# Graph attention with residual and layer norm on one core: another load order, peaks turned elsewhere, masks and results on other engines

## The chip, the cores and the metric

The kernel runs on one core of a Trainium2 chip. The metric is the time of one execution on the device in microseconds (us). TensorE (PE) multiplies matrices, VectorE (DVE), ScalarE (ACT) and GpSimd (POOL) do the element-wise work, SyncE (SP) and ScalarE start transfers (DMA), each on a queue of its own. Engines run side by side and are held together by semaphores only. SBUF is the core's memory, PSUM the memory into which TensorE writes (eight banks here: `ps_u[0..3]` and `ps_s[0..3]`, each 128 x 512 f32).

## The reference

512 target nodes `x` (512 x 128), 512 neighbours `h` (512 x 128), an adjacency matrix `adj` (512 x 512, int32, about 3% ones), 8 heads of 16 channels, f32. The edge types are the adjacency itself, so every edge that counts has type 1:

```python
msg = h_neigh[None] + E[edge_types]
q = (h_target @ Wq.T + bq).reshape(Bt, H, DH)
k = (msg @ Wk.T + bk).reshape(Bt, Bn, H, DH)
v = (msg @ Wv.T + bv).reshape(Bt, Bn, H, DH)
scores = jnp.einsum('bhd,bnhd->bhn', q, k) / np.sqrt(DH)
scores = jnp.where(adjacency[:, None, :] == 0, -1e9, scores)
attn = jax.nn.softmax(scores, axis=-1)       # and 0 where masked
out = jnp.einsum('bhn,bnhd->bhd', attn, v).reshape(Bt, d) @ Wo.T + bo
return _layernorm(x + out)                   # no scale, no shift
```

## The kernel before, in words

**Tiling.** The 8 heads are two groups (q = 0, 1) of four, each head on a strip of 32 partitions: 16 channels, and in row 16 of the strip a place where the peak of the row is carried. The 512 targets are four tiles of 128. A *macro* m (0 to 7) is one tile (m // 2) with one group of heads (m % 2); a macro has four *units* g, one for each head.

**Two passes for each macro.** First PE computes the scores with targets on the partitions (`unit`, L521, into `ps_u`). DVE adds the mask from `mask_max` and takes the maximum of each row (`unit_max`, L412), the *peak*. The peaks then go into the spare row of q: in macros 0, 1 and 7 by a turn on PE (`turn_peaks`, L550) and an add on DVE (`add_peaks`, L424), in the others by small DMAs from SP (L223). Then PE computes the scores again with neighbours on the partitions (`scores`, L594, into `ps_s`; in macro 7 partly into `ps_u`), with the peak already subtracted. ACT takes exp (L293). Masked entries are made zero in one of three ways, by head: PE puts the mask into the bank before the scores (`mask_scores`, L578), POOL multiplies the probabilities by the adjacency (L260, heads in `POOL_HEADS`), or DVE takes the minimum with mask + BIG (L431, heads in `DVE_HEADS`). `values` (L614) multiplies with v and a column of ones, which gives the sum and its denominator. `copy_o` brings that to SBUF.

**Order.** It is written out by hand for each engine. In PE's loop over p from 2 to 7 (L706 to L720), the units of macro p, the scores of macro p - 2 and the values of macro p - 3 lie side by side. Exps go through the heads in the order 2, 3, 0, 1 (`HEADS`).

**The start** (L664 to L705). PE warms up with six products of zeros. The loads come in parts: SP issues the first part of qin (first q weights, biases, 128 columns of x), the second part of kin (half of h), adj tile 0, half of the transposed adjacency `adj_t`, and the rest; ACT issues the first part of kin, its third part (second k weights), the second part of qin (384 columns of x and, behind them, the second q weights), vin and bv. PE then does the k and q products of group 0, macro 0's units, the q product of group 1 for tile 0 (`project_q(1, ...)`, L680), the k products of group 1, the q product of group 0 for the other tiles, and macro 1's units in two pairs, between which stand the q product of group 1 for the other tiles and the turn of macro 0's peaks. The product of msg and the v weights (L703) follows, then the masks of macro 0.

**The end** (L721 to L738). With `PARTS`, the four target tiles are three parts: tiles 0 and 1, tile 2, tile 3. For each part the sums are turned (`turn_o`, L625), divided by their denominators on DVE (`normalise`, L440 and L443), turned back (`turn_back`, L637), copied (`copy_back`), added to x + bo (`residual`, L642) and multiplied with the output weights (`project`, L660). Layer norm is: statistics (L463, L466) on DVE, the root on ACT (`deviation`, L355), the reciprocal (L471) and the result (`finish`, L475) on DVE. SP stores each part when its results are there. Part 0 goes through all this while the last macros' values are still being computed.

Of the kernel before, what the change touches and what calls it, by code (L numbers as in the profile page):

```python
# [10 lines left out]
ALU = mybir.AluOpType  # L11
ACT = mybir.ActivationFunctionType

P = 128
BT = BN = 512
# [12 lines left out]
WARM = 6  # L28
# [6 lines left out]
KW0, KB, KE, KH, KW1 = 0, P, P + 2, P + 4, P + 4 + BN  # L35
KIN = KW1 + P
HALF = BN // 2

QW0, QB, QBO, QX, QW1 = 0, P, P + 2, P + 3, P + 3 + BT
QIN = QW1 + P  # L40
# [10 lines left out]
POOL_HEADS = [[3, 1], [3, 0], [2, 3], [2, 3], [2, 3], [2, 3, 1], [2], [2]]  # L51
DVE_HEADS = [[], [1], [1], [1], [1], [], [], []]
# [10 lines left out]
def attention_kernel(nc, kin, qin, vin, bv, adj, adj_t, out):  # L63
    with ExitStack() as ctx:
# [47 lines left out]
        rstd = sb("rstd", [P, BT // P, 1])  # L112
        y_sb = sb("y_sb", [P, BT // P, D])
# [29 lines left out]
        y_ready, y_out = sem("y_ready"), sem("y_out")  # L143
# [5 lines left out]
        w_q = [qin_sb[:, QW0:QW0 + P], qin_sb[:, QW1:QW1 + P]]  # L149
# [36 lines left out]
        back_bank = [ps_u[1], ps_u[1], ps_s[3]]  # L186
        out_bank = [slot(LASTM), ps_s[0], ps_s[2]]
# [10 lines left out]
        def _(sp):  # L198
# [12 lines left out]
            load_adj(0)  # L211
# [15 lines left out]
            for tiles in PARTS:  # L227
                sp.wait_ge(y_ready, tiles.stop)
                sp.dma_start(out_v[:, tiles.start:tiles.stop, :],
                             y_sb[:, tiles.start:tiles.stop, :]).then_inc(y_out, 16)  # L230
# [36 lines left out]
        def _(act):  # L267
            act.dma_start(kin_sb[:, 0:KH + HALF], kin[:, 0:KH + HALF]).then_inc(kin_in[0], 16)
            act.dma_start(kin_sb[:, KW1:KIN], kin[:, KW1:KIN]).then_inc(kin_in[2], 16)
            act.dma_start(qin_sb[:, QX + P:QIN], qin[:, QX + P:QIN]).then_inc(qin_in[1], 16)  # L270
# [46 lines left out]
            for n, cols in enumerate(halves):  # L317
# [5 lines left out]
                                 bias=q_bias(0)).then_inc(q_act, 1)  # L323
            act.wait_ge(q_proj, 4)
            nc.scalar.activation(q_sb[:, 1, P:BT], ps_s[2][:, 0:BT - P], ACT.Identity,
                                 bias=q_bias(1)).then_inc(q_act, 1)
            mask_for_max(1)
# [29 lines left out]

            copy_o(LASTM)
            deviation(0)
# [6 lines left out]
        def _(dve):  # L366
# [12 lines left out]
            nc.vector.tensor_scalar(k_less[:], kin_sb[:, KB:KB + 2], minus[:], None, ALU.subtract).then_inc(less_ready, 1)  # L379
            dve.wait_ge(less_ready, 1)  # L380
            dve.wait_ge(k_proj, 1)
            nc.vector.tensor_tensor(k_bias[:, 0:1], ps_s[0][:, 0:1], k_less[:, 0:1], ALU.add).then_inc(bias_ready, 1)
            dve.wait_ge(qin_in[0], 16)
            dve.wait_ge(q_proj, 1)
            nc.vector.tensor_scalar(q_sb[:, 0, 0:P], ps_s[2][:, 0:P], q_bias(0), None, ALU.add).then_inc(q_dve, 1)
# [4 lines left out]
            dve.wait_ge(adj_in[0], 16)  # L390
# [82 lines left out]
            def finish(i):  # L473
                dve.wait_ge(rstd_ready, part_of(i) + 1)
                nc.vector.tensor_scalar(y_sb[:, i, :], out_of(i), mean_var[:, i, 0:1], rstd[:, i, :],  # L475
                                        ALU.subtract, ALU.mult).then_inc(y_ready, 1)
# [295 lines left out]
```

## Time and profile before

| | |
|---|---|
| median of 3 runs | 52.37 us (52.26 to 52.46) |
| profiled execution | 52.51 us, of which the span from first to last instruction is 50.7 us |
| PE, DVE, ACT, POOL busy | 44.8, 32.5, 30.6, 23.6 us |
| DMA | 3.46 MB, most of it in the first 13 us |

Times in rows count from the span's start. A row of the chain of waits says what the last instruction hung on at that moment; a row of the timeline says what an engine did. `x` and a number is how many instructions a row holds together. A PE operation in f32 is two instructions. PEld are TensorE's weight loads, ACTq and SPq the issue of transfers.

### The profile page before, as it was taken

The numbers are of one execution on the slowest core, as the hardware profiler recorded it, in microseconds if no ns is written. First come the engines' busy times: TensorE is split into PE (matmuls) and PEld (weight loads), VectorE is DVE, ScalarE is ACT, GpSimd is POOL, SyncE is SP. The second block draws the span as 40 slices with busy tenths as digits, with TensorE's granted clock in tenths as the row PEclk, the third lists the DMA queues.
The fourth block names the chain that finished last, engine by engine and source line by source line (L and its number), as shares of the span: only waits on it lengthen the run. The fifth ranks groups of instructions, "written<-read, shape, count | busy, mean of one in ns | idle before, by whom it ended". The sixth has DMA issues, their size and how long they took to land.

```text
span 50.7 us, 1779 instructions
## 1 busy us (share of the span) xinstructions
PE 44.8 (88%) x689; PEld 32.7 (65%) x689; DVE 32.5 (64%) x114; ACT 30.6 (60%) x62; POOL 23.6 (46%) x26
## 2 busy tenths in 40 slices
PE   0999977999999999999999999999999989989200
PEld 0328827555769488699698786997566758757000
DVE  3511629955944998969989969999301062559840
ACT  0056802826143999969959959696249899144400
POOL 4700000086018396896948919939958290000000
PEclk9999999999999999999999999999999999999996
DMA  0498997995000011110010110100000000000311
GB/s 0 88 359 229 249 315 220 362 375 208 27 13 0 0 7 1 1 1 13 0 1 1 1 20 0 1 0 13 0 0 0 13 0 0 0 0 0 103 52 52
DMA packets 6087, 3.46 MB, mean 68 GB/s; under 512 B 3136, under 2 KB 5440, under 8 KB 6080
## 3 DMA queue, kind: packets, MB, share of 16 engines
q1 hardware_dynamic: 5360, 2.64, 19.3%
q10 hardware_dynamic: 720, 0.72, 4.4%
q8 instruction: 5, 0.08, 0.7%
q14 instruction: 2, 0.02, 0.1%
HBM read 3.08 MB, written 0.26 MB: 66 GB/s over the span
## 4 chain that ended last, share of the span: by engine, by line
PE 73%; DMA 12%; DVE 4%; ACT 3%; ACTq 2%; issue 1%
PE ps_s L594 21%; PE ps_u L521 13%; DMA qin_sb<-qin 12%; PE ps_u L614 10%; PE ps_s L578 6%; PE ps_s L614 4%; PE ps_s L518 4%; ACT probs L293 2%; PE ps_s L703 2%; PE ps_u L625 2%; PE ps_s L515 2%; DVE y_sb L475 2%; PE ps_u L550 2%; PE ps_u L578 1%; PE ps_u L637 1%
## 5 line engine op out<-in xcount | busy, mean ns | idle before, releaser
L412 DVE CUSTOM_DVE_ANT_0 masked<-ps_u,mask_max 128x512 bf16<-128x512 f32 x32 | 20.5, 687 | 3.5 <-PE ps_u L521 1.4
L260 POOL TENSOR_TENSOR probs<-probs,adj_t_sb 128x512 int32<-128x512 int32 x15 | 18.8, 1274 | 6.6 <-ACT probs L293 6.6
L521 PE MATMUL ps_u<-k_sb,q_sb 32*128 32x512 f32 (+1 forms) x80 | 16.4, 534 | 0.0
L293 ACT ACTIVATE probs<-ps_s 128x512 f32<-128x512 f32 x25 | 13.2, 599 | 4.9 <-PE ps_s L594 4.6
L594 PE MATMUL ps_s<-q_sb,k_sb 32*128 32x128 f32 x160 | 9.9, 281 | 0.0
L594 PEld LDWEIGHTS ps_s<-q_sb,k_sb 32*128 32x128 f32 x160 | 8.7, 186 | 0.4 <-issue 0.4
L521 PEld LDWEIGHTS ps_u<-k_sb,q_sb 32*128 32x128 f32 x80 | 5.9, 184 | 2.9 <-issue 2.1
L244 POOL TENSOR_SCALAR mask_t<-adj_t_sb 128x512 bf16<-128x512 int32 x1 | 1.9, 1930 | 8.0 <-DMA adj_t_sb<-adj_t 8.0
L614 PE MATMUL ps_u<-probs,v_ones 128*32 128x128 f32 x160 | 5.4, 276 | 0.0
L594 PE MATMUL ps_s<-qs,k_sb 32*128 32x128 f32 x72 | 5.2, 279 | 0.0
L594 PEld LDWEIGHTS ps_s<-qs,k_sb 32*128 32x128 f32 x72 | 4.6, 186 | 0.4 <-DVE qs L424 0.4
L614 PEld LDWEIGHTS ps_u<-probs,v_ones 128*32 128x32 f32 x160 | 4.1, 109 | 0.7 <-issue 0.2
L512 PE MATMUL ps_u<-zeros 128*128 128x512 bf16 x6 | 2.7, 630 | 1.2 <-DVE zeros L367 1.2
L518 PE MATMUL ps_s<-qin_sb 128*128 128x128 f32 (+1 forms) x8 | 2.8, 443 | 0.6 <-DMA qin_sb<-qin 0.6
L578 PE MATMUL ps_s<-mask_t,ident 128*128 128x512 bf16 x10 | 3.4, 385 | 0.0
L614 PE MATMUL ps_s<-probs,v_ones 128*32 128x128 f32 x96 | 3.2, 276 | 0.0
L275 ACT ACT_TABLE_LOAD x1 | 1.3, 1283 | 3.1 <-issue 3.1
L515 PE MATMUL ps_s<-kin_sb 128*128 128x256 f32 (+1 forms) x8 | 3.0, 482 | 0.0
L451 DVE TENSOR_SCALAR o_sb<-ps_s,guard 128x128 f32<-128x128 f32 x2 | 0.7, 350 | 3.3 <-PE ps_s L614 3.3
L431 DVE SCALAR_TENSOR_TENSOR probs<-mask_t,ps_s 128x512 f32<-128x512 bf16 x4 | 2.7, 685 | 0.1
L614 PEld LDWEIGHTS ps_s<-probs,v_ones 128*32 128x32 f32 x96 | 2.4, 109 | 0.4 <-ACT probs L293 0.2
L518 PEld LDWEIGHTS ps_s<-qin_sb 128*128 128x128 f32 x8 | 1.6, 225 | 1.6 <-DMA qin_sb<-qin 1.0
(84 smaller groups left out, 54.2 us busy)
## 6 DMA issues: line engine op xcount, KB each, us to landing
adj_sb<-adj SPq DMA_DIRECT2D x4, 256.0 KB, 8.4
adj_t_sb<-adj_t SPq DMA_DIRECT2D x2, 512.0 KB, 8.8
q_sb<-peak SPq DMA_DIRECT2D x20, 0.5 KB, 2.0
qin_sb<-qin ACTq DMA_DIRECT2D x1, 256.0 KB, 6.2
kin_sb<-kin ACTq DMA_DIRECT2D x1, 194.0 KB, 2.9
qin_sb<-qin SPq DMA_DIRECT2D x1, 129.5 KB, 2.7
kin_sb<-kin SPq DMA_DIRECT2D x1, 128.0 KB, 2.9
vin_sb<-vin ACTq DMA_DIRECT2D x1, 128.0 KB, 6.7
```

The lines of the kernel that those rows point to most:

```text
L244: nc.gpsimd.tensor_scalar(mask_t[:, :, tile(i)], adj_t_sb[:, :, tile(i)], 0.0, -BIG, ALU.is_equal, ALU.mult).then_inc(mask_t_ready[i], 1)
L260: nc.gpsimd.tensor_tensor(p, p, adj_t_sb[:, :, tile(m // 2)], ALU.mult).then_inc(pool_masked, 1)
L293: nc.scalar.activation(to, s, ACT.Exp, scale=SCALE).then_inc(exped, 1)
L412: nc.vector.tensor_tensor_reduce(masked[:, g, :], bank_of(m, g)[:], mask_max[:, m // 2, :], 1.0, FLOOR, ALU.add, ALU.max, to).then_inc(uni ...
L431: nc.vector.scalar_tensor_tensor(probs[:, m, g, :, :], mask_t[:, :, tile(m // 2)], BIG, s, ALU.add, ALU.min).then_inc(dve_masked, 1)
L512: nc.tensor.matmul(ps_u[0][:], zeros[:, 0:P], zeros[:], start=True, stop=True)
L515: nc.tensor.matmul(to, w_k[q], rhs, start=True, stop=True).then_inc(k_proj, 1)
L518: nc.tensor.matmul(to, w_q[q], x_t[:, cols], start=True, stop=True).then_inc(q_proj, 1)
L521: return nc.tensor.matmul(bank_of(m, g)[:, cols], q_sb[strip(g), m % 2, tile(m // 2)], k_sb[strip(g), m % 2, cols], start=True, stop=True)
L578: nc.tensor.matmul(score_bank(m, g)[:], ident[:], mask_t[:, :, tile(m // 2)], start=True, stop=False, skip_group_check=True)
L594: last = nc.tensor.matmul(score_bank(m, g)[:, tile(t)], k_sb[strip(g), q, tile(t)], shifted_q[strip(g), :], start=not by_pe(m, g), stop=Tr ...
L614: last = nc.tensor.matmul(sum_of(m)[strip(g), :], v_ones[:, t, QUAD * q + g, :], probs[:, m, g, t, :], start=(t == 0), stop=(t == NT - 1))
```

## The change

- `kin` gets the second q weights as its last 128 columns (so its third part is 128 KB), `qin` loses them (its second part is 192 KB).
- adj tile 0 is loaded in two halves, columns 0 to 255 by SP in the old place, columns 256 to 511 by ACT ahead of the second part of qin. Five warming products instead of six.
- PE starts with the q product of group 0, DVE with its add, ahead of the k product and bias. The q and k products of group 1 no longer wait for qin's second part; that wait stands behind them.
- Macro 0's peaks are turned between the two pairs of macro 1's units; the q product of group 1 for the other tiles comes behind the second pair and goes to `ps_s[0]` instead of `ps_s[2]`. ACT's mask for adj tile 1 comes ahead of the copy of that product.
- Macro 6's heads 2 and 3 are masked by POOL and heads 0 and 1 by DVE (before: 2 by POOL, the others by PE); macro 7's head 2 by POOL, head 0 by DVE, heads 3 and 1 by PE (before: 2 by POOL).
- `turn_back(0)` and `(1)` use the bank of the turned sums (`slot(LASTM)`), and part 0's output goes to `ps_u[1]`; the waits are exchanged accordingly.
- Results of tiles 0 and 1 are made on ACT, as scale times input plus offset; DVE computes the offset. The deviation of part 0 comes ahead of the last `copy_o` on ACT, its reciprocal ahead of `normalise(1)` on DVE. Each part has its own semaphore for the store.

```diff
 EPS = 1e-5
-WARM = 6
-KW0, KB, KE, KH, KW1 = 0, P, P + 2, P + 4, P + 4 + BN
-KIN = KW1 + P
+WARM = 5
+KW0, KB, KE, KH, KW1, QW1 = 0, P, P + 2, P + 4, P + 4 + BN, 2 * P + 4 + BN
+KIN = QW1 + P
...
-QW0, QB, QBO, QX, QW1 = 0, P, P + 2, P + 3, P + 3 + BT
-QIN = QW1 + P
+QW0, QB, QBO, QX = 0, P, P + 2, P + 3
+QIN = QX + BT
...
-POOL_HEADS = [[3, 1], [3, 0], [2, 3], [2, 3], [2, 3], [2, 3, 1], [2], [2]]
-DVE_HEADS = [[], [1], [1], [1], [1], [], [], []]
+POOL_HEADS = [[3, 1], [3, 0], [2, 3], [2, 3], [2, 3], [2, 3, 1], [2, 3], [2]]
+DVE_HEADS = [[], [1], [1], [1], [1], [], [0, 1], [0]]
...
         rstd = sb("rstd", [P, BT // P, 1])
...
         std_ready, rstd_ready = sem("std_ready"), sem("rstd_ready")
...
         w_k = [kin_sb[:, KW0:KW0 + P], kin_sb[:, KW1:KW1 + P]]
-        w_q = [qin_sb[:, QW0:QW0 + P], qin_sb[:, QW1:QW1 + P]]
+        w_q = [qin_sb[:, QW0:QW0 + P], kin_sb[:, QW1:QW1 + P]]
...
         turn_bank = [slot(LASTM), ps_u[0], ps_u[3]]
-        back_bank = [ps_u[1], ps_u[1], ps_s[3]]
-        out_bank = [slot(LASTM), ps_s[0], ps_s[2]]
+        back_bank = [slot(LASTM), slot(LASTM), ps_s[3]]
+        out_bank = [ps_u[1], ps_s[0], ps_s[2]]
...
             sp.dma_start(kin_sb[:, KH + HALF:KW1], kin[:, KH + HALF:KW1]).then_inc(kin_in[1], 16)
-            load_adj(0)
+            sp.dma_start(adj_sb[:, 0, halves[0]], adj_v[:, 0, halves[0]]).then_inc(adj_in[0], 16)
...
             out_v = out.rearrange("(i p) d -> p i d", p=P)
-            for tiles in PARTS:
-                sp.wait_ge(y_ready, tiles.stop)
+            for tiles, ready in zip(PARTS, y_ready):
+                sp.wait_ge(ready, len(tiles))
...
             act.dma_start(kin_sb[:, KW1:KIN], kin[:, KW1:KIN]).then_inc(kin_in[2], 16)
+            act.dma_start(adj_sb[:, 0, halves[1]], adj[0:P, halves[1]]).then_inc(adj_in[0], 16)
...
                                  bias=q_bias(0)).then_inc(q_act, 1)
+            mask_for_max(1)
             act.wait_ge(q_proj, 4)
-            nc.scalar.activation(q_sb[:, 1, P:BT], ps_s[2][:, 0:BT - P], ACT.Identity,
+            nc.scalar.activation(q_sb[:, 1, P:BT], ps_s[0][:, 0:BT - P], ACT.Identity,
                                  bias=q_bias(1)).then_inc(q_act, 1)
-            mask_for_max(1)
...
+            deviation(0)
             copy_o(LASTM)
-            deviation(0)
+            act.wait_ge(rstd_ready, 1)
+            act.wait_ge(off_ready, 1)
+            for i in PARTS[0]:
+                nc.scalar.activation(y_sb[:, i, :], out_of(i), ACT.Identity, bias=mean_off[:, i, :],
+                                     scale=rstd[:, i, :]).then_inc(y_ready[0], 1)
...
             nc.vector.tensor_scalar(k_less[:], kin_sb[:, KB:KB + 2], minus[:], None, ALU.subtract).then_inc(less_ready, 1)
+            dve.wait_ge(qin_in[0], 16)
+            dve.wait_ge(q_proj, 1)
+            nc.vector.tensor_scalar(q_sb[:, 0, 0:P], ps_s[2][:, 0:P], q_bias(0), None, ALU.add).then_inc(q_dve, 1)
...
             nc.vector.tensor_tensor(k_bias[:, 0:1], ps_s[0][:, 0:1], k_less[:, 0:1], ALU.add).then_inc(bias_ready, 1)
-            dve.wait_ge(qin_in[0], 16)
-            dve.wait_ge(q_proj, 1)
-            nc.vector.tensor_scalar(q_sb[:, 0, 0:P], ps_s[2][:, 0:P], q_bias(0), None, ALU.add).then_inc(q_dve, 1)
...
                                     ALU.add).then_inc(k_dve, 1)
-            dve.wait_ge(adj_in[0], 16)
+            dve.wait_ge(adj_in[0], 32)
...
                 nc.vector.tensor_scalar(y_sb[:, i, :], out_of(i), mean_var[:, i, 0:1], rstd[:, i, :],
-                                        ALU.subtract, ALU.mult).then_inc(y_ready, 1)
+                                        ALU.subtract, ALU.mult).then_inc(y_ready[part_of(i)], 1)
...
                     mask_probs(p - 2, g)
+            for g in DVE_HEADS[LASTM - 1]:
+                mask_probs(LASTM - 1, g)
...
             copy_back(0)
+            for g in DVE_HEADS[LASTM]:
+                mask_probs(LASTM, g)
...
             moments(0)
+            invert_deviation(0)
+            dve.wait_ge(rstd_ready, 1)
+            nc.vector.scalar_tensor_tensor(mean_off[:], mean_var[:, 0:2, 0:1], -1.0, rstd[:, 0:2, :], ALU.mult,
+                                           ALU.mult).then_inc(off_ready, 1)
...
             normalise(2)
-            invert_deviation(0)
-            finish(0)
-            finish(1)
...
                 else:
-                    pe.wait_ge([shifted, v_copied, q_act, q_act][g], [1, 1, 3, 2][g])
+                    pe.wait_ge([q_act, v_copied, q_act, q_act][g], [3, 1, 1, 2][g])
...
                     pe.wait_ge(unit_maxed[1], MACROS)
-                else:
-                    exp_done(LASTM - 1, [3, 0, 1][m - 5])
+                elif m == 5:
+                    exp_done(LASTM - 1, 3)
...
                     pe.wait_ge(unit_maxed[0], MACROS)
+                elif part == 1:
+                    pe.wait_ge(dve_masked, done_by(DVE_HEADS, LASTM))
                 else:
-                    exp_done(LASTM, [0, 1][part - 1])
+                    exp_done(LASTM, 1)
...
                 if part == 0:
-                    exp_done(LASTM, 3)
+                    pe.wait_ge(shifted, len(TURNED))
...
                 if part == 0:
-                    pe.wait_ge(shifted, len(TURNED))
+                    exp_done(LASTM, 3)
...
+            pe.wait_ge(qin_in[0], 16)
+            project_q(0, ps_s[2][:, 0:P], slice(0, P))
...
             project_k(0, ps_s[0][:, 0:HALF + 1], kin_sb[:, KH - 1:KH + HALF])
-            pe.wait_ge(qin_in[0], 16)
-            project_q(0, ps_s[2][:, 0:P], slice(0, P))
...
                 unit(0, g, halves[1]).then_inc(unit_scored[g], 1)
-            pe.wait_ge(qin_in[1], 16)
...
                 project_k(1, ps_s[n][:, 0:HALF], h_t[:, cols])
+            pe.wait_ge(qin_in[1], 16)
...
                 if pair[0] == 0:
-                    project_q(1, ps_s[2][:, 0:BT - P], slice(P, BT))
...
                     turn_peaks(0)
+            pe.wait_ge(shifted, 1)
+            project_q(1, ps_s[0][:, 0:BT - P], slice(P, BT))
...
         "kin": np.concatenate([w_k[:, 0], strips(np.asarray(L0_gnn_bk)).T, np.asarray(L0_gnn_E).T,
-                               np.asarray(L0_gnn_h_neigh).T, w_k[:, 1]], axis=1),
+                               np.asarray(L0_gnn_h_neigh).T, w_k[:, 1], w_q[:, 1]], axis=1),
         "qin": np.concatenate([w_q[:, 0], strips(np.asarray(L0_gnn_bq)).T, np.asarray(L0_gnn_bo).reshape(D, 1),
-                               x.T, w_q[:, 1]], axis=1),
+                               x.T], axis=1),
```

## Rows read from the trace of the kernel before

**Rows 1.** The page, part 1: busy time, share of the span, instructions.
```profile
PE 44.8 (88%) x689; PEld 32.7 (65%) x689; DVE 32.5 (64%) x114; ACT 30.6 (60%) x62; POOL 23.6 (46%) x26
```
**Rows 2.** The chain of waits in order of time: start, duration, what.
```profile
1.64 6.20 DMA qin_sb<-qin
...
9.24 0.65 PE ps_s L518 x2
9.88 1.06 PE ps_u L521 x8
...
14.30 0.43 PE ps_s L578 x2
...
35.62 0.75 PE ps_s L578 x3
...
37.84 0.75 PE ps_u L578 x3
...
39.71 1.09 ACT probs L293 x2
...
40.94 0.41 PE ps_u L637 x2
...
43.45 1.01 PE ps_s L614 x32
```
**Rows 3.** A stretch: us; busy PE, PEld, DVE, ACT, POOL; PEclk, DMA, GB/s.
```profile
7.20:7.90 0.70, 0.07 (x5) 0.02 (x1) 0.50 (x3) 0.00 (x0) 0.00 (x0) 1.00 0.84 287
```
**Rows 4.** DMA issues of 1.5 to 2.3: number, size, us to landing.
```profile
adj_sb<-adj SPq DMA_DIRECT2D x1, 256.0 KB, 5.7
...
adj_t_sb<-adj_t SPq DMA_DIRECT2D x1, 512.0 KB, 8.1
...
vin_sb<-vin ACTq DMA_DIRECT2D x1, 128.0 KB, 6.7
```
**Rows 5.** Timeline, issues of transfers: start, duration, line, what.
```profile
1.62 0.43 SPq L203 DMA_DIRECT2D adj_sb<-adj  x1
...
2.10 0.43 SPq L207 DMA_DIRECT2D adj_t_sb<-adj_t  x1
2.12 0.45 ACTq L271 DMA_DIRECT2D vin_sb<-vin  x1
```
**Rows 6.** Timeline, DVE, mask of tile 0 and last maximum of macro 0.
```profile
7.40 0.43 DVE L391 TENSOR_SCALAR mask_max<-adj_sb 128x512 bf16<-128x512 int32 x1 [0.91 <-DMA adj_sb<-adj]
...
10.31 0.08 DVE L412 DVE_READ_ACCUMULATOR2_ANT turn_peak<- 128x1 f32 x1
```
**Rows 7.** Timeline of the end, DVE, ACT and POOL.
```profile
33.76 3.73 POOL L260 TENSOR_TENSOR probs<-probs,adj_t_sb 128x512 int32<-128x512 int32 x3 [0.83 <-ACT probs L293]
...
37.50 2.81 ACT L293 ACTIVATE probs<-ps_s 128x512 f32<-128x512 f32 x5 [1.44 <-PE ps_s L594]
...
37.97 0.29 DVE L424 TENSOR_TENSOR qs<-ps_u,q_sb 128x128 f32<-128x128 f32 x1 [1.98 <-PE ps_u L550]
...
40.20 1.57 ACT L293 ACTIVATE probs<-ps_u 128x512 f32<-128x512 f32 x3
...
40.84 0.35 DVE L451 TENSOR_SCALAR o_sb<-ps_s,guard 128x128 f32<-128x128 f32 x1 [2.58 <-PE ps_s L614]
...
43.90 0.30 DVE L466 BATCH_NORM_AGGREGATE mean_var<-stats 128x2 f32<-128x6 f32 x2
...
44.52 0.37 ACT L297 ACTIVATE o_sb<-ps_s,guard 128x128 f32<-128x128 f32 x1 [1.23 <-PE ps_s L614]
...
45.96 0.73 DVE L475 TENSOR_SCALAR y_sb<-ps_u,mean_var,rstd 128x128 f32<-128x128 f32 x2
```
**Rows 8.** Groups by line and shape: count, busy us, mean ns, idle before.
```profile
L431 DVE SCALAR_TENSOR_TENSOR probs<-mask_t,ps_s 128x512 f32<-128x512 bf16 x4 | 2.7, 685 | 0.1
...
L379 DVE TENSOR_SCALAR k_less<-kin_sb,minus 128x2 f32<-128x2 f32 x1 | 0.2, 228 | 1.3 <-DMA kin_sb<-kin 1.3
```
**Rows 9.** Line 518, weight loads: ns shortest, median, longest; first and last start.
```profile
L518 PEld LDWEIGHTS ps_s<-qin_sb x8: 186/190/337, 4.3 to 11.0; 128*128 128x128 f32 x8
```

More of the change, by code:

```diff
@@ L112, in attention_kernel @@
         rstd = sb("rstd", [P, BT // P, 1])
+        mean_off = sb("mean_off", [P, 2, 1])
         y_sb = sb("y_sb", [P, BT // P, D])
@@ L142, in attention_kernel @@
         std_ready, rstd_ready = sem("std_ready"), sem("rstd_ready")
-        y_ready, y_out = sem("y_ready"), sem("y_out")
+        off_ready, y_out = sem("off_ready"), sem("y_out")
+        y_ready = [sem(f"y_ready{part}") for part in range(len(PARTS))]
         h_t = kin_sb[:, KH:KH + BN]
```

## The prediction, made before the changed kernel was run

> **What bounds the kernel now.** I read the shares of busy time first [rows 1]: TensorE (PE) is busy for 88% of the 50.7 us span, every other engine for under two thirds. Then the chain of waits in order of time [rows 2], since a share is only an average. From 7.88 to 39.7 the chain is PE and nothing else, so work that is taken off PE there, or a wait in front of it, counts in full. It leaves PE at two places. The first is the load of the second part of qin, from 1.64 to 7.84, behind which PE does nothing in 7.2 to 7.9 [rows 3]. The second is an exp at 39.71 to 40.80, which PE awaits before the turn at 40.94. From 44.46 on, the chain is a ladder of short steps through PE, VectorE (DVE), ScalarE (ACT) and a last store. So there are two terms: the load at the start, and the stretch from 35.6 to 44.5. What lies between them (14.3 to 35.6) has no edit in it, and moves as a whole with its start.
>
> **The start.** Three landings matter [rows 2, 4, 5]. Issue plus time to landing gives: adj tile 0 at 1.62 + 5.7 = 7.3 (the third transfer on SP's queue), the second part of qin at 1.64 + 6.2 = 7.8 (third on ACT's), vin at 2.12 + 6.7 = 8.8 (fourth on ACT's).
>
> *Loads.* The second q weights move out of qin into the last part of kin, which lands early. So the q product that waited until 7.88, and the two k products behind it (0.87), start when the units of macro 0 end, at about 7.2, and are over by 7.2 + 0.5 + 0.9 = 8.6. PE's next need is the rest of x (qin, now 192 KB instead of 256). Half of the adjacency tile goes in ahead of it on ACT's queue, so it is the fourth there, as vin is now, with the same 642 KB up to its end (194 + 128 + 128 + 192, against 194 + 64 + 256 + 128). I take vin's landing, 8.8. Then the wide q product (0.65, [rows 2]) and units of macro 1 start at 8.8 + 0.65 = 9.45, against 9.88: a gain of 0.43. Bounds: if the load landed as early as now (7.84), PE would go on from 8.6 to 9.25, a gain of 0.63; if it landed where adj_t's first half does (2.10 + 8.1 = 10.2) units would start at 10.85, a loss of 1.0.
>
> *Halved adjacency tile.* It lands with the later of its halves. SP's half is third with 128 KB less ahead and in it; ACT's half takes the third place, where 256 KB landed at 7.84. I take 7.4 for both, near 7.3, with ends 6.9 and 7.84. It has a second meaning now: the peaks of macro 0 are turned right behind the first four half-row products of macro 1, with no q product between. That turn needs the fourth maximum, which now comes 10.39 - 7.3 = 3.1 after the landing [rows 6], so at 10.5. PE arrives at 9.45 + 1.06 = 10.51. Both agree; at 7.84 the turn would start at 10.94.
>
> The Trainium skill (DMA: Bandwidth & Descriptors, "Issuing engines are not separate DMA queues") says that transfers started by several engines run on the same 16 DMA engines and only the issue time is saved, which speaks against a gain from giving half a tile to ACT's queue. The trace agrees so far that SP's and ACT's third transfers landed 0.5 us apart. By it the half would land at 7.84, as above.
>
> *Product order.* The wide second q product goes behind all of macro 1's units, on bank 0. Same two instructions, same path: zero. Its wait for the shifted q (turn end 10.9, add of 0.29 behind one more maximum, 11.5) is over before PE comes at 12.0. From there PE's work to the masks of macro 0 is as before: turn 0.36, units 1.06, q 0.84, values' product 1.09, so they start at 10.51 + 3.35 = 13.86, against 14.30. **Gain 0.44, I take 0.4**; ends 0.65 and -1.0. ACT's copy of that q product (0.58) lies beside the 1.09 of the values' product; uncovered it costs 0.6. ACT's mask for adj tile 1, moved ahead of it, finds ACT idle for 1.3 us there.
>
> *q product first, five warming products for six.* The first k product starts at 3.70, where the sixth warming product ends. Now the q product takes that place and the k product follows, 0.2 to 0.4 earlier or as late as now. DVE's add for q goes ahead of the k bias with it. ACT has one more DMA to issue (0.45, as its others), which pushes its table load and first activation to 5.1; it first needs to act at about 5.2. Whatever this brings or costs up to 0.35 is covered: PE is ready at 8.6 and waits for the load at 8.8 anyway (and at 7.88 today). Zero, ends +0.2 and -0.3; without the cover it is the same 0.3.
>
> **The end.** *Masks off PE.* Macro 6 loses its three mask products (0.75 in the chain from 35.62), one head going to GpSimd (POOL) and two to DVE. Macro 7 loses one of its three (0.25 of 0.75). There the saving is capped by the path turn, add on DVE (0.29, [rows 7]), weight load: from the turn's end at 37.84 the scores could begin at 38.52, against 38.59. So 0.75 + 0.07 = 0.82: scores of macro 7 run 37.77 to 38.87. ACT starts its eight exps when the scores of macro 6 are there, 0.75 earlier, at 36.75 instead of 37.50 [rows 7]; they took 4.27 in all (to 41.77), so they end at 41.0.
>
> *Who takes the masks.* A DVE mask is 0.685 [rows 8], a POOL one 1.25 (3.73 for three, [rows 7]). DVE has nothing else between the add and 40.8 today [rows 7]: its two masks of macro 6 follow the third and fourth exp, 38.4 to 39.8, before the copy of o5 (sums ready at 39.9). The one of macro 7 follows the seventh exp (40.55) and the copy-back: 40.8 to 41.5. POOL's three masks of macro 5 end at 37.49 [rows 7]; macro 6's two run 37.5 to 40.1, macro 7's one to 41.4. Without this cover each DVE mask costs 0.7, each POOL one 1.25.
>
> *The turn back.* Its bank is now the one of the turned sums, free since the add at 38.26, so the wait for exp at 40.94 goes. What is late next is POOL's second mask of macro 6 (40.1), for the values of that macro. PE: scores end 38.87, values of macro 5 (1.01) to 39.9, turn back to 40.25, values of macro 6 to 41.26, residual and projection (1.09) to 42.35, values of macro 7 to 43.36. The last is at 44.46 today [rows 2]. **Gain 1.10.** Bounds: 1.3 if PE's steps pack closer; 0.4 if masks or exps come late by one POOL mask's half (0.6).
>
> *ScalarE results.* Two results (0.73 of DVE, [rows 7]) go to ACT, where one of 128 x 128 takes 0.37; there ACT has room between the copy of o7 and the next copy-back (end of values + 0.46 to + 1.36). But DVE's reciprocal of the deviation and a new small operation (mean times reciprocal) now stand before the reciprocal of the sums. Aggregates end 0.75 after the projection, the root takes 0.28, the reciprocal 0.16; the new one I put at 0.2, near the 128 x 2 subtraction (0.23, [rows 8]), ends 0.1 and 0.69. With hops of 0.04, DVE comes free 0.50 behind the end of the values, instead of the 0.41 at which it starts the reciprocal of the sums. **Cost 0.1**, ends 0 and 0.5. Behind it wait the turn back of part 1, its copy on ACT and all of the last stores. The copy of o7, now behind the root on ACT, is 0.03 late. Moving the results off DVE brings nothing on the path: the last statistics wait for PE's projection. The per-part store semaphores change no order.
>
> **Sum.** 0.4 + 1.1 - 0.1 = 1.4. The profiled execution took 52.51 in all, 1.8 around its span of 50.7, and is 0.14 above the median of the runs. So 51.1 on its scale and 52.37 - 1.4 = 51.0 on the median's.
>
> **Rivals.**
> - *The end gains, the start does not* (51.4): the adjacency half on ACT's queue lands at 7.84 or the rest of x at 9.2, and the turn of the peaks, stripped of the product that hid it, gives the 0.4 back. For it: the turn's 3.1 behind the landing leaves no slack. Against: fewer bytes ahead. Chance 0.22.
> - *Masks become the bound at the end* (51.6): POOL takes 1.25 a mask with 0.15 of slack at 40.1, so a late exp passes straight to PE. Half a POOL mask late: 1.4 - 0.6. Chance 0.10.
> - *Slower: the rest of x lands late* (52.7). One mechanism: PE waits for it before the wide q product, and it stands behind one more transfer on its queue, among SP's 512 KB of adj_t. The start's gain of 0.4 turns into a loss of 1.0 at a landing of 10.2, which still leaves 52.4; slower begins beyond 10.2, and at 10.5 it is 52.7. Against: vin, in the same place, is at 8.8. Chance 0.04.
> - *The clock* (52.2). TensorE's first weight loads take 337 ns against 190 later [rows 9], as at the lower of its two levels (1.2 and 2.4 GHz), though the granted clock reads 1.00 [rows 3]. With one warming product less and a gap before the first load lands, the products and units up to 8.6 (about 3 us of PE) could stay at the lower level: up to 1.5 more, of which 0.2 is covered; 1.2 with what overlaps. The Trainium skill (TensorE: Matmul & The Clock Gate, "Part 1: The HAM clock gate") has the array start at half rate until it has been kept busy, counting time rather than matmuls, and warns that the moment varies from run to run. Here PE goes on working in the removed product's place. Chance 0.06.
> - *None of it* (52.4): an edit undoes the other. Chance 0.01.
>
> The forecast itself (start 0.1 to 0.65, end 0.8 to 1.2) has 0.57.
>
> **Numbers.** 51.0; range 50.5 to 51.9: below, the start's 0.65 with a packed end; above, masks late and no gain at the start. 0.5% is 0.26 us, about what a measurement of this kernel can tell. Faster by more: all of the forecast and the first two rivals and a part of the clock, 0.91; within: 0.05; slower: 0.04.
>
> **What would show it.** In the profile after: the q product of the second weights starts at 7.2, not 7.9; the wide one at about 8.8, right behind a landing of qin; the turn of the peaks at about 10.5, the masks of macro 0 at 13.9. No mask product of macro 6; scores of macro 7 about 1.2 earlier than 38.6; no wait for an exp at the turn back; the last values end about 42.9. The reciprocal of the sums starts 0.5 behind them. I am wrong if the start's waits for qin grow past 9.4, if PE waits for POOL or DVE before the values of macros 6 and 7, or if DVE's new operation is nearer 0.7.

## The result and the profile after

The changed kernel takes 50.56 us (median of 4 runs, 50.42 to 50.76) against 52.31: a ratio of 0.967 (95% interval 0.962 to 0.971). 51.0 was forecast, so 1.75 us were gained where 1.4 were expected. The two profiled executions lie 2.0 apart (50.50 and 52.51), more than the medians, and the experiments show why: the start scatters. An execution more than 1.5% above the fastest of its kernel counts as disturbed; the ratios, and the medians called undisturbed below, leave such executions out, among them the profiled ones of e2 (52.13) and e8 (52.79).

Busy time by engine, the page of the kernel after (before: [rows 1]). PE has 1.1 us less, DVE, ACT and POOL 1.0 to 1.1 more each:

```profile
PE 43.7 (90%) x684; PEld 32.7 (67%) x684; DVE 33.5 (69%) x116; ACT 31.6 (65%) x64; POOL 24.7 (51%) x27
```

The chain of waits after (before: [rows 2]), start, duration, what. The lines of the changed kernel are: L531 q products, L528 k products, L687 the product of the second k weights with the edge vector E ("e product", one column), L534 units, L563 turns of peaks, L720 the product of msg and the v weights (the values' product), L591 mask products, L607 scores, L627 values, L653 the turn back, L510 the new offset on DVE, L448 the reciprocal of the sums, L483 a result on DVE:

```profile
8.57 0.65 PE ps_s L531 x2
9.22 1.06 PE ps_u L534 x8
10.28 0.38 PE ps_s L563 x8
...
12.56 0.89 PE ps_s L720 x8
13.45 0.43 PE ps_s L591 x2
...
34.78 1.10 PE ps_s L607 x32
35.89 0.36 PE ps_u L563 x8
36.24 0.54 PE ps_u L591 x2
36.78 0.32 PE ps_s L607
...
37.90 1.01 PE ps_s L627 x32
38.91 0.37 PE ps_u L653 x2
39.28 1.06 PE ps_s L627 x32
...
42.74 0.16 DVE mean_off L510
42.90 0.16 DVE r_denom L448
...
46.33 0.41 DVE y_sb L483
```

The load of qin is gone from this chain, which now begins with the warming products on PE. The masks of macro 0 begin at 13.45 instead of 14.30. From there to the scores of macro 6, or to the mask products that stood before them, it is 21.33 against 21.32: nothing changed in the middle. From there the scores of macro 7 begin 2.00 later, where it was 38.59 - 35.62 = 2.97 before, and no exp stands ahead of the turn back.

Two stretches serve from here on: the *start*, up to the beginning of macro 0's masks, and the *rest*, from there to the end of the last result: 48.35 + 0.41 - 14.30 = 34.46 before, 46.33 + 0.41 - 13.45 = 33.29 after. So the profiled pair gained 0.85 at the start and 1.17 in the rest.

DMA issues after (before: [rows 4]): KB and us to landing. SP issued its half of the tile at 1.62, ACT its half at 1.64 and the rest of x at 2.12, so they landed at 4.9, 5.8 and 7.6:

```profile
adj_sb<-adj SPq DMA_DIRECT2D x1, 128.0 KB, 3.3
adj_sb<-adj ACTq DMA_DIRECT2D x1, 128.0 KB, 4.2
...
qin_sb<-qin ACTq DMA_DIRECT2D x1, 192.0 KB, 5.5
vin_sb<-vin ACTq DMA_DIRECT2D x1, 128.0 KB, 6.0
```

The timeline after: weight loads of the k products and the e product, the first maximum (L420), weight loads of the values' product, DVE's two masks of macro 6 (L439), POOL's second mask of macro 6 with the one of macro 7 behind it (L262), and weight loads of the values of macro 6:

```profile
3.80 1.41 PEld L528 LDWEIGHTS ps_s<-kin_sb 128*128 128x128 f32 x4
...
5.29 0.76 PEld L687 LDWEIGHTS ps_s<-kin_sb 128*128 128x128 f32 x2
...
7.45 0.69 DVE L420 CUSTOM_DVE_ANT_0 masked<-ps_u,mask_max 128x512 bf16<-128x512 f32 x1 [0.53 <-PE ps_u L534]
...
12.08 1.18 PEld L720 LDWEIGHTS ps_s<-vin_sb,msg 128*128 128x128 f32 x8
...
37.58 1.28 DVE L439 SCALAR_TENSOR_TENSOR probs<-mask_t,ps_s 128x512 f32<-128x512 bf16 x2 [0.91 <-ACT ps_s L296]
...
37.87 2.53 POOL L262 TENSOR_TENSOR probs<-probs,adj_t_sb 128x512 int32<-128x512 int32 x2
...
39.23 0.84 PEld L627 LDWEIGHTS ps_s<-probs,v_ones 128*32 128x32 f32 x32 [0.19 <-ACT probs L296]
```

The first maximum waits for PE, no longer for the tile. The four loads at 3.80 and the two at 5.29 take 350 to 380 ns each with what lies between them, as at TensorE's lower clock level; before, the e product's pair, at 5.52, took 0.41 together.

### The profile page after: what moved, and what is told of

The parts are those of the page before. It is cut to its first block, busy times and chain, and to the rows that moved or that the text cites. A ratio compares the mean times of both kernels' runs of the same rounds, so it can differ in the third digit from the quotient of the medians.

```text
span 48.7 us, 1777 instructions
## 1 busy us (share of the span) xinstructions
PE 43.7 (90%) x684; PEld 32.7 (67%) x684; DVE 33.5 (69%) x116; ACT 31.6 (65%) x64; POOL 24.7 (51%) x27
## 4 chain that ended last, share of the span: by engine, by line
PE 85%; DVE 7%; ACT 1%; issue 1%
PE ps_s L607 22%; PE ps_u L534 16%; PE ps_u L627 11%; PE ps_s L531 5%; PE ps_s L528 5%; PE ps_u L525 5%; PE ps_s L627 4%; PE ps_s L591 4%; PE ps_s L720 2%; DVE y_sb L483 2%; DVE stats L471 2%; PE ps_u L563 2%; PE ps_u L653 1%; PE ps_u L658 1%; PE ps_u L641 1%
## 5 line engine op out<-in xcount | busy, mean ns | idle before, releaser
L420 DVE CUSTOM_DVE_ANT_0 masked<-ps_u,mask_max 128x512 bf16<-128x512 f32 x32 | 20.4, 687 | 4.3 <-issue 2.0
L262 POOL TENSOR_TENSOR probs<-probs,adj_t_sb 128x512 int32<-128x512 int32 x16 | 20.0, 1273 | 4.9 <-ACT probs L296 4.9
L534 PE MATMUL ps_u<-k_sb,q_sb 32*128 32x512 f32 (+1 forms) x80 | 16.2, 532 | 0.0
L296 ACT ACTIVATE probs<-ps_s 128x512 f32<-128x512 f32 x23 | 12.2, 598 | 4.0 <-PE ps_s L607 3.9
L607 PE MATMUL ps_s<-q_sb,k_sb 32*128 32x128 f32 x160 | 9.9, 281 | 0.0
L607 PEld LDWEIGHTS ps_s<-q_sb,k_sb 32*128 32x128 f32 x160 | 8.7, 186 | 0.2 <-issue 0.2
L534 PEld LDWEIGHTS ps_u<-k_sb,q_sb 32*128 32x128 f32 x80 | 5.9, 184 | 2.8 <-issue 2.1
L627 PE MATMUL ps_u<-probs,v_ones 128*32 128x128 f32 x160 | 5.4, 276 | 0.0
L607 PE MATMUL ps_s<-qs,k_sb 32*128 32x128 f32 x72 | 5.2, 279 | 0.0
L607 PEld LDWEIGHTS ps_s<-qs,k_sb 32*128 32x128 f32 x72 | 4.6, 186 | 0.4 <-DVE qs L432 0.4
L439 DVE SCALAR_TENSOR_TENSOR probs<-mask_t,ps_s 128x512 f32<-128x512 bf16 x6 | 4.0, 684 | 1.0 <-ACT ps_s L296 0.9
L627 PEld LDWEIGHTS ps_u<-probs,v_ones 128*32 128x32 f32 x160 | 4.1, 109 | 0.7 <-issue 0.2
L296 ACT ACTIVATE ps_s<-ps_s 128x512 f32<-128x512 f32 x6 | 3.5, 605 | 0.0
L525 PE MATMUL ps_u<-zeros 128*128 128x512 bf16 x5 | 2.3, 628 | 1.2 <-DVE zeros L375 1.2
L627 PE MATMUL ps_s<-probs,v_ones 128*32 128x128 f32 x96 | 3.2, 275 | 0.0
L528 PE MATMUL ps_s<-kin_sb 128*128 128x256 f32 (+1 forms) x8 | 2.9, 507 | 0.0
L627 PEld LDWEIGHTS ps_s<-probs,v_ones 128*32 128x32 f32 x96 | 2.5, 109 | 0.4 <-ACT probs L296 0.2
L591 PE MATMUL ps_s<-mask_t,ident 128*128 128x512 bf16 x7 | 2.5, 387 | 0.0
L283 ACT ACTIVATE mask_max<-adj_sb 128x512 bf16<-128x512 int32 x3 | 1.9, 633 | 0.8 <-DMA adj_sb<-adj 0.8
L253 POOL TENSOR_TENSOR v_ones<-v_sb,bv_sb 128x512 f32<-128x512 f32 x1 | 1.3, 1268 | 2.2 <-ACT v_sb L332 2.2
```

The costliest lines, as they stand in the source:

```text
L262: nc.gpsimd.tensor_tensor(p, p, adj_t_sb[:, :, tile(m // 2)], ALU.mult).then_inc(pool_masked, 1)
L296: nc.scalar.activation(to, s, ACT.Exp, scale=SCALE).then_inc(exped, 1)
L420: nc.vector.tensor_tensor_reduce(masked[:, g, :], bank_of(m, g)[:], mask_max[:, m // 2, :], 1.0, FLOOR, ALU.add, ALU.max, to).then_inc(uni ...
L439: nc.vector.scalar_tensor_tensor(probs[:, m, g, :, :], mask_t[:, :, tile(m // 2)], BIG, s, ALU.add, ALU.min).then_inc(dve_masked, 1)
L525: nc.tensor.matmul(ps_u[0][:], zeros[:, 0:P], zeros[:], start=True, stop=True)
L528: nc.tensor.matmul(to, w_k[q], rhs, start=True, stop=True).then_inc(k_proj, 1)
```

## The experiments

The ratio is to the kernel before on the same chip. Since the start scatters by more than most edits bring, each kernel is also read by the chain of its one profiled execution, cut as above. The edits are shown shortened: waits, banks and array layouts that follow from them are left out.

| kernel | median of all, us | undisturbed | ratio (95%) | start | rest |
|---|---|---|---|---|---|
| before | 52.31 | 52.31 | | 14.30 | 34.46 |
| changed | 50.56 | 50.56 | 0.967 (0.962 to 0.971) | 13.45 | 33.29 |
| e1 whole tile | 50.67 | 50.67 | 0.970 (0.966 to 0.974) | 13.63 | 33.28 |
| e2 old masks | 52.01 | 51.41 | 0.982 (0.976 to 0.988) | 14.20 | 34.19 |
| e3 results on DVE | 50.90 | 50.90 | 0.972 (0.967 to 0.977) | 13.86 | 33.29 |
| e4 six warming products | 50.61 | 50.60 | 0.976 (0.970 to 0.982) | 13.09 | 33.28 |
| e5 old turn order | 51.17 | 51.07 | 0.975 (0.969 to 0.981) | 14.30 | 33.28 |
| e6 before, banks only | 51.90 | 51.88 | 0.997 (0.993 to 1.001) | 13.48 | 34.20 |
| e7 before, weights only | 51.69 | 51.57 | 0.991 (0.987 to 0.996) | 13.36 | 34.46 |
| e8 k product first | 51.15 | 51.11 | 0.982 (0.976 to 0.989) | 15.76 | 33.28 |
| e9 changed, again | 50.88 | 50.48 | 0.965 (0.958 to 0.971) | 13.65 | 33.30 |
| e10 gap filled | 50.87 | 50.87 | 0.976 (0.971 to 0.981) | 13.57 | 33.29 |
| e11 k first, six | 50.50 | 50.46 | 0.966 (0.962 to 0.971) | 13.38 | 33.29 |
| e12 seven | 50.88 | 50.80 | 0.977 (0.972 to 0.983) | 13.27 | 33.28 |

The kernel before, run beside e1, e2, e3 and e5, has an undisturbed median of 52.30; beside e4, e6, e7 and e8 it has 52.10, beside e9 to e12 52.12.

**e1.** The tile whole on SP's queue again.
```diff
-sp.dma_start(adj_sb[:, 0, halves[0]], ...); act.dma_start(adj_sb[:, 0, halves[1]], ...)
+load_adj(0)
```


> The changed kernel with adj tile 0 loaded whole by SP again (one part undone; 50.6 us is the time of the changed kernel). Theory (weights' move is what counts): the rest of x is 192 KB and third on ACT's queue again, lands at 7.6 or earlier; the tile lands at 7.3 as in the kernel before, the first maximum starts at 7.8 instead of 7.45, the turn of the peaks at 10.45 instead of 10.28, the masks of macro 0 at 13.6 instead of 13.45: 50.8. Rival (the halving counts): with the tile whole, both it and the rest of x land as late as before (7.3 and 7.8) or later and the turn waits for the maxima to 10.7 or beyond: 51.1 or more.

50.67 is near the theory's 50.8, but both landings came earlier than it took them. DMA issues of e1, the tile and the rest of x, issued at 1.62 and 1.64:
```profile
adj_sb<-adj SPq DMA_DIRECT2D x1, 256.0 KB, 5.0
...
qin_sb<-qin ACTq DMA_DIRECT2D x1, 192.0 KB, 5.2
```
The tile is there at 6.6 and its mask is made by 7.1; the first maximum begins at 7.62 and waits for PE, so no maximum waits for the tile. The start is 0.18 later, but the first use of qin, which waits for its first part, was at 3.58 instead of 3.42. The halving brought nothing here that can be told: in these two profiles it made the tile land 0.8 earlier (5.8 against 6.6) and the rest of x 0.8 later (7.6 against 6.8).

**e2.** The masks of macros 6 and 7 as before.
```diff
-POOL_HEADS = [..., [2, 3], [2]];  DVE_HEADS = [..., [0, 1], [0]]
+POOL_HEADS = [..., [2], [2]];     DVE_HEADS = [..., [], []]
```


> The changed kernel with macro 6's and 7's masks as before (macro 6: three products on PE, one head on POOL; macro 7: three on PE, one on POOL). Theory: scores of macro 7 begin 2.97 behind the end of the values of macro 4 instead of 2.00, all behind moves by 1.0: 51.5. Rival (the masks on DVE and POOL cost nearly what they save further on, since the copy of o5 and the values of macro 6 wait for them): 50.6 to 50.9.

The rest is 34.19, so the masks are worth 0.90 of it; the undisturbed medians give 51.41 - 50.56 = 0.85, and the theory's 51.5 holds. The start of this one profile is also 0.75 later than the changed kernel's; 0.58 of that is its slow units of macro 0 (below). The chain of e2:
```profile
14.20 0.43 PE ps_s L591 x2
...
35.52 0.75 PE ps_s L591 x3
...
37.73 0.75 PE ps_u L591 x3
...
40.60 0.37 PE ps_u L653 x2
...
47.98 0.41 DVE y_sb L483
```

**e3.** Results of tiles 0 and 1 on DVE.
```diff
-deviation(0); copy_o(LASTM); y_sb = Identity(out * rstd + mean_off) on ACT
+copy_o(LASTM); deviation(0); ... finish(0); finish(1) on DVE, behind normalise(2)
```


> The changed kernel with the results of tiles 0 and 1 on DVE, the deviation of part 0 behind the last copy of sums, and no offset operation. Theory: the ladder from the projection to the reciprocal of the sums (1.46 in the profile after, 1.42 before) gets 0.05 to 0.1 shorter, and the first statistics of part 1 wait for DVE's results by at most 0.06: 50.5 to 50.6, no difference that can be told. Rival (DVE's 0.8 of results held up the last parts): 50.9 or more.

The median, 50.90, is where the rival had it, but the ratio's interval overlaps the changed kernel's, and the rest is 33.29 in both. The results on ACT are worth nothing, and cost nothing. What is later in e3's profile is the start, 13.86 instead of 13.45, in code that was not edited: the rest of x landed at 8.69, and PE, done with the k products, waited for it (L525 is a q product here):

```profile
2.12 6.57 DMA qin_sb<-qin
8.69 0.04 issue
8.73 0.91 PE ps_s L525 x2
```

**e5.** The wide q product of group 1 between the pairs again, ahead of the turn, in its old bank, and ACT's copy of it ahead of ACT's mask.
```diff
+project_q(1, ps_s[2][:, 0:BT - P], slice(P, BT))
 turn_peaks(0)
...
-project_q(1, ps_s[0][:, 0:BT - P], slice(P, BT))
```


> The changed kernel with the wide q product of group 1 between the pairs of macro 1's units again, ahead of the turn, in its old bank, and ACT's copy ahead of its mask for adj tile 1. Theory (0.2 of the start's gain is the place of the long product: ahead of the values' product it hides four weight loads): masks of macro 0 start 0.2 later, at 13.65: 50.8. Rival (place means nothing, the 0.2 comes from elsewhere): 50.6.

The chain of e5, and from its timeline the weight loads of the values' product (L719 here):
```profile
9.88 1.06 PE ps_u L534 x8
10.95 0.84 PE ps_s L531 x2
...
13.21 1.09 PE ps_s L719 x8
14.30 0.43 PE ps_s L591 x2
```
```profile
13.14 0.97 PEld L719 LDWEIGHTS ps_s<-vin_sb,msg 128*128 128x128 f32 x8 [0.33 <-issue]
```
From macro 1's units to the masks it is 4.42, as before; changed, 13.45 - 9.22 = 4.23. In the changed kernel the values' product stands behind a long product, under which its first weight loads start (12.08, the product at 12.56), and takes 0.89; in e5 it stands behind short ones, its loads start at 13.14, the product at 13.21, and it takes 1.09. The place is worth 0.19, as the theory had it. The other 0.66 of e5's later start (macro 1's units at 9.88 instead of 9.22) is 0.11 of a later first load of qin and 0.55 of macro 0's slow units (1.70 instead of 1.15), see below; so the median of 51.07, above the 50.8 of the theory, is no measure of the place.

**e6.** Before, with the banks exchanged.
```diff
-back_bank = [ps_u[1], ps_u[1], ps_s[3]];  out_bank = [slot(LASTM), ps_s[0], ps_s[2]]
+back_bank = [slot(LASTM), slot(LASTM), ps_s[3]];  out_bank = [ps_u[1], ps_s[0], ps_s[2]]
```


> The kernel before (52.3) with one edit: banks of the turn back and of part 0's output exchanged, with their waits. Theory: PE no longer waits 0.24 for an exp ahead of the turn back, but then waits in front of the residual or the values of macro 6 for exps that end at 41.77 whatever PE does; values of macro 6 need the last exp of macro 6 (39.7) only, values of macro 7 start at 43.2: gain 0.2: 52.1. Rival (the wait is only moved): 52.3.

The rest is 34.20: 0.26 gone, which with e2's 0.90 makes 1.16 of the 1.17. The undisturbed median moved by 0.2, as the theory had it, but its ratio just reaches 1, so the time alone shows no gain. The start, in untouched code, was 13.48 instead of 14.30: in this execution the second part of qin landed 5.4 after its issue, not 6.2. The chain of e6:

```profile
1.65 5.38 DMA qin_sb<-qin
...
13.48 0.43 PE ps_s L578 x2
...
47.27 0.41 DVE y_sb L475
```

**e7.** Before, with the second q weights in kin and the wait behind the three products.
```diff
+project_q(1, ...); project_k(1, ...) x2
 pe.wait_ge(qin_in[1], 16)
-project_q(1, ...); project_k(1, ...) x2
```


> The kernel before (52.3) with one edit: the second q weights in the last part of kin, and PE's wait for the rest of x behind the three products that need the weights. Theory: PE's stand of 0.6 goes, the products start at 7.25, and macro 1's units at 9.25 instead of 9.88; the tile's landing at 7.3 to 7.4 is covered by the old order, where the turn comes behind the wide product: gain 0.6: 51.7. Rival (the tile and the k bias behind it hold up ACT's copies of k and the gain): units at 9.6, gain 0.3: 52.0.

The rest is unchanged. The undisturbed medians give this one move 52.10 - 51.57 = 0.53, near the theory's 0.6 and near all that the start gained in the medians (0.6, below); the ratio's interval is 0.2 to 0.7, so by time alone the rival's 0.3 is not excluded. The trace speaks for the theory: macro 1's units began at 8.94, where the theory had 9.25 and the rival 9.6. The chain of e7:

```profile
8.94 1.06 PE ps_u L521 x8
...
13.36 0.43 PE ps_s L578 x2
...
47.41 0.41 DVE y_sb L475
```

**e4, e8.** Six warming products; k product first with five.
```diff
-WARM = 5
+WARM = 6
```
```diff
-project_q(0, ps_s[2][:, 0:P], slice(0, P))      # and DVE's add for q
 project_k(0, ps_s[0][:, 0:HALF + 1], ...)       # and DVE's k bias
+project_q(0, ps_s[2][:, 0:P], slice(0, P))
```


> The changed kernel with six warming products instead of five. In the profile after, weight loads take 337 ns up to about 5.2 and the loads of the e product at 5.3 are slow too, while in the profile before they are at 190 ns by 5.5; the first units start at 6.06 against 5.94. Theory (one warming product less delays the clock's rise): loads are fast earlier, the first units start at 5.9 and the whole moves 0.1 to 0.2: 50.4. Rival (the rise comes at a moment of its own, whatever is in front): the q product starts 0.25 later, units start at 6.1 to 6.3: 50.6 to 50.8.

> The changed kernel with the k product ahead of the q product again, on PE and for DVE's bias and add. Theory (the bias chain k product, bias, copy on ACT decides when the first units start, and the q product stands in it): bias at 4.9 instead of 5.18, first units 0.1 to 0.3 earlier: 50.4. Rival (DVE's second half of k at 6.04 to 6.52 decides): units start earlier but their second half does not, 50.6.

Weight loads of e4 (the first fence) and e8: the last loads of the k products (e4) and those of the q product (e8), then in both the loads of the e product and of macro 0's units.
```profile
4.44 0.30 PEld L528 LDWEIGHTS ps_s<-kin_sb 128*128 128x128 f32 x2 [0.19 <-DMA kin_sb<-kin]
4.76 0.41 PEld L687 LDWEIGHTS ps_s<-kin_sb 128*128 128x128 f32 x2
5.74 0.77 PEld L534 LDWEIGHTS ps_u<-k_sb,q_sb 32*128 32x128 f32 x16 [0.57 <-issue]
```
```profile
4.48 0.76 PEld L531 LDWEIGHTS ps_s<-qin_sb 128*128 128x128 f32 x2
...
5.76 0.76 PEld L687 LDWEIGHTS ps_s<-kin_sb 128*128 128x128 f32 x2
6.54 1.37 PEld L534 LDWEIGHTS ps_u<-k_sb,q_sb 32*128 32x128 f32 x16
```
e4's loads are fast early and its start is the earliest of all, as its theory had it, but its median, 50.60, is the rival's and no better than the changed kernel's. e8 missed both its numbers (50.4 and 50.6). In its profiled execution all of macro 0's units and the three products behind them ran slowly (the k products 1.75 instead of 1.03), and the start was 2.3 later than the changed kernel's; its other executions took 50.61 to 51.23.

**e9 to e12**, on one chip: the changed kernel again; two small warming products more; k first with six; seven.
```diff
+for _ in range(2): matmul(ps_u[0][:, 0:P], zeros[:, 0:P], zeros[:, 0:P])   # e10
```


> The changed kernel itself, to stand beside the next three on one chip. From the eight runs so far: from the start of macro 0's masks to the end of the span it is 35.25 whatever the start did, so only the start moves. With five warming products the first weight load of about 190 ns or less in f32 came at 5.6 to 10.7 in six profiles, with six at 3.9 to 5.1 in four. Theory: it will be behind 5.4 here too, and the masks of macro 0 at 13.4 or later: 50.6. Rival (chance): it lies anywhere between 3.9 and 7.

> The changed kernel with two more warming products of 128 columns behind the five of 512, which fill about 0.2 of the stand between 3.3 and the first load's landing and delay nothing. Theory A (the stand of TensorE after the warming products is what puts the clock's rise off): fast loads before 5.2, masks of macro 0 at 13.1, 0.3 to 0.4 less than the changed kernel. Theory B (the amount of warming work counts, 0.2 is only half a product): between the changed kernel and six products: 0.1 to 0.2 less. Rival (chance): no difference.

> The changed kernel with k product first and six warming products. With five, the order k first left a stand of 0.6 behind the warming products, and the clock rose at about 10.7 in its profile (units of macro 0 took 2.09 instead of 1.15 to 1.3), median 51.15. Theory: with six the rise comes before 5.2 in this order too, so the order costs or brings at most 0.1 beside six products with q first, and it is 0.4 to 0.6 faster than with five: 50.5 to 50.7. Rival (the order itself is slow): 51.0 or more.

> The changed kernel with seven warming products: the q product can start at 4.1 only instead of 3.4 to 3.6. Theory (clock): fast loads from about 4.1 to 4.6 on, so q and k products take 1.6 instead of 2.5 and the first units start at 6.0 as in the changed kernel, but at full speed: masks of macro 0 at 13.2 to 13.4, 0 to 0.2 faster than the changed kernel, and less scatter. Rival: the 0.6 delay is paid in full: 50.9 or more.

The two weight loads of the e product are a mark that every profile has. With six or seven warming products (before, e4, e6, e7, e11, e12) they took 0.41 together in 6 of 6 profiles, where they began between 4.76 and 5.52. With five (changed, e1, e2, e3, e5, e8, e9) or e10's they began between 5.29 and 5.76 and took 0.57 to 0.76 in 7 of 8; in e9 the rise had come, at 5.58. In e2, e5 and e8 macro 0's units were slow too (1.36 to 1.38 for their loads, at most 0.77 else). The marks of e9 and of e11, whose order is e8's:
```profile
4.08 1.41 PEld L528 LDWEIGHTS ps_s<-kin_sb 128*128 128x128 f32 x4
5.58 0.41 PEld L687 LDWEIGHTS ps_s<-kin_sb 128*128 128x128 f32 x2
```
```profile
5.16 0.41 PEld L687 LDWEIGHTS ps_s<-kin_sb 128*128 128x128 f32 x2
```
So with one warming product less TensorE's clock rises later in most profiles. e9 came as its theory had it (fast loads behind 5.4, masks at 13.4 or later). The filled gap did not mend the rise in e10's one profile (0.73 at 5.31), and brought no time: its rival holds.

What this costs in time depends on the order. With the k product first, six warming products beat five: 50.46 against 51.11, with ratios of 0.966 and 0.982 whose intervals lie apart, and e11's theory holds. That the later rise of the clock makes this 0.65 is argued: e8's profile shows it, but no profile shows one of its usual executions. With the q product first, no more than five helped: six, seven and the filled gap (50.60, 50.80, 50.87; over all executions 50.61, 50.88, 50.87) are no faster than the changed kernel (50.56 and 50.48; over all 50.56 and 50.88). e12's masks began at 13.27, as its theory had them, but the time that it forecast (up to 0.2 less) did not come. Why q first loses nothing at five is open. No version was shown to beat the changed kernel.

## Why the prediction was right, point by point

**The middle and the sum's form.** Right: the rest does not depend on the start. It is 33.28 to 33.30 in all ten executions with the new end, whose starts lay between 13.09 and 15.76.

**The start (0.4 forecast).** The direction was right, the size in part luck. In the medians it is 1.75 - 1.17 = 0.6, with e7's 0.53 behind it; in the profiled pair it is 0.85, beyond the end of 0.65 that I had given. The terms were off:

- The rest of x landed at 7.6, not 8.8: its place on the queue was taken from vin's row, and one row does not give a landing. The same transfer at the same place landed 5.4 to 6.6 behind its issue in ten profiles (changed, e2 to e5, e8 to e12). In the changed kernel's profile PE could use it from 8.2 on, when the wide product's weight loads start under the k products. It was there by then, so PE went on without a stand at 8.57, which was the bound that I gave as 0.63, and it measured 0.66. In e3, e10 and e11 it landed at 8.2 to 8.7, and PE waited for it; macro 1's units began 0.1 to 0.4 later for that.
- The 0.43 was read against a late landing. In e6, the old start with an earlier one, macro 1's units began at 9.07, not 9.88, and in e7, with the moved weights, at 8.94. What the move brings in one execution depends on where the load lands.
- The tile landed at 5.8, not 7.4, and "both agree" at 10.5 was wrong: the fourth maximum was there at 9.97, and the turn at 10.28 waited for nothing but PE. The 3.1 behind the tile's landing was no fixed distance, since now the first maximum waited for PE's units. The halving, for which I forecast earlier maxima, decides nothing (e1).
- That the order of the wide product is "zero" failed too: it is worth 0.19 (e5).

The rule of the Trainium skill (DMA: Bandwidth & Descriptors, "Issuing engines are not separate DMA queues"), that only issue time is saved by a second engine, agrees with e1: in one profile each, halved over both queues, the tile landed 0.8 earlier and the rest of x 0.8 later.

**The masks (0.82).** 0.90 by e2: 0.97 up to the scores of macro 7, less 0.06 behind them, nearly all of it in the values of macro 6 (next point). I took 0.68 from the turn's end to the scores as a path through DVE that would stay; it is 0.54 (36.24 to 36.78). The 0.68 still held PE's own mask products: the weight load of the scores came 0.05 after the add (36.72, 36.67) instead of 0.26.

**Who takes them.** Right: DVE's pair ran 37.6 to 38.9, POOL's second of macro 6 ended at 39.1, and the weight loads of that macro's values began at 39.23. TensorE stood 0.19 ahead of them, against 0.17 in e2 and before, and the values take 1.06 in the chain instead of 1.01. The trace names an exp as what they waited for; that it was POOL's mask, which ended 0.1 before them, is argued. For it speaks e2, where POOL has no such second mask and the chain has 1.01. So the rival of the masks as the bound came with 0.05 of its 0.6.

**The turn back (0.24 and closer steps).** Right: 0.26 in e6.

**ScalarE results (cost 0.1).** The ladder was as forecast (the new operation 0.16, near the 0.2 taken), but the cost is 0.0 (e3). The reciprocal of the sums began 1.46 behind the end of the projection (42.90 - 41.44), in e3 1.42, but from there to the start of the last result it was 3.43 against 3.49.

**The clock.** Called covered, "zero, ends +0.2 and -0.3", with a rival of 1.2. What the runs show lies between: the rise came later in the profile after, and the loads of the first units began at 6.06 instead of 5.94. In e2 and e5 macro 0's units took 0.6 longer. The one case beyond the rival's 1.2 is e8's profiled execution: its start is 2.4 later than e11's, which has the same order, the same moment of its first load (3.89) and six warming products; the undisturbed medians of the two differ by 0.65. The Trainium skill (TensorE: Matmul & The Clock Gate, "Part 1: The HAM clock gate") says that time and not the number of matmuls counts and that the moment varies between runs. The trace agrees with the second: with five products the rise came before 5.6 in e9 and behind the k products in e8. Of the first, no run separates the two.

Why 1.75 and not 1.4: 0.17 in the rest (masks 0.08, results 0.1), which e2 and e3 show, and 0.2 at the start. That the latter is the earlier landing and the place of the long product is argued from the one pair of profiles, in which these two alone make 0.85. Of the signs that I named, the q product of the second weights began at 7.29 (forecast 7.2), the last values ended at 42.45 (42.9), and the reciprocal of the sums began 0.45 behind them (0.5).

## What to carry to other kernels

Cut the chain where nothing was edited: if the stretch behind the cut is the same to 0.02 in every execution, an edit's worth can be read from one profile, even where medians scatter by 0.5. A transfer's landing is a range, not a number: before costing an order of loads by one row, look for the moment from which the engine that it feeds can use it. Here that was 8.2 in the profile after, and a landing counted only beyond such a moment, in three of ten profiles. And what warms TensorE is part of the start: count it before taking it out, in the order that will be run.

## What was not expected of the hardware

The same code's second part of qin landed 6.2 after its issue in one execution and 5.4 in another (before and e6), and the start followed by 0.8. The granted clock reads 1.00 in every stretch of the start, while the weight loads there take nearly twice their later time: with f32 and 128 x 128, 337 ns against 190 (before: [rows 9]). Durations of like loads are the better witness of TensorE's level.
